# A transformer layer of 16 sequences: the last seven software-pipeline bodies in an order of their own, half of the last low parts on VectorE, x in a ring of three

**Profile.** The page is one execution under the profiler, slowest core; times in us unless marked ns, Lnnn a source line. Parts: engine busy times, 40 slices in busy tenths (PEclk is TensorE's granted clock), DMA queues, the critical chain, the costliest instruction groups (busy, mean ns, idle before and its releaser), DMA issues.

```text
span 715.9 us, 19138 instructions
## 1 busy us (share of the span) xinstructions
PE 657.8 (92%) x5940; PEld 555.0 (78%) x5940; DVE 589.1 (82%) x1559; ACT 555.4 (78%) x2458; POOL 575.9 (80%) x676
## 2 busy tenths in 40 slices
PE   3278898999999999999999999999999999999895
PEld 2166676888788788888888888888888888887774
DVE  6456666989898998999899999898999999896453
ACT  3266767988888897989888888899898989884332
POOL 5440337889797998999898989898989999888884
PEclk9999655999999999999999999999999999999999
DMA  4766668678777769696877777877879695804120
GB/s 156 189 144 153 147 156 220 173 183 213 194 205 212 194 159 250 157 242 178 226 191 201 209 206 202 224 201 204 214 180 228 175 261 142 223 21 151 59 81 15
DMA packets 193861, 127.78 MB, mean 178 GB/s; under 512 B 110640, under 2 KB 170720, under 8 KB 193632
## 3 DMA queue, kind: packets, MB, share of 16 engines
q1 hardware_dynamic: 193760, 126.56, 67.2%
HBM read 96.36 MB, written 30.17 MB: 177 GB/s over the span
## 4 chain that ended last, share of the span: by engine, by line
PE 54%; POOL 19%; issue 9%; ACT 6%; DVE 5%; DMA 4%; SPq 2%; POOLq 0%; DVEq 0%; ACTq 0%
PE ps_Y L1340 10%; PE ps_s L1272 10%; POOL xl L549 7%; PE ps_O L1295 6%; POOL xs L543 6%; ACT p L721 4%; PE ps_A L1210 3%; PE ps_B L1210 3%; PE ps_B L1212 3%; PE ps_B L1211 3%; PE ps_A L1212 3%; PE ps_A L1211 3%; POOL l_xn L512 2%; PE ps_M L1323 2%; DMA k<-k_scr 2%
## 5 line engine op out<-in xcount | busy, mean ns | idle before, releaser
L721 ACT ACTIVATE p<-ps_s,nmx 128x96 f32<-128x96 f32 x1024 | 330.6, 342 | 37.9 <-DVE nmx L922 35.1
L721 ACT ACTIVATION_READ_ACCUMULATOR p<-ps_s,nmx 128x1 f32 x1024 | 214.1, 209 | 0.0
L543 POOL TENSOR_TENSOR xs<-h,sbc 128x512 f32<-128x512 f32 x128 | 165.6, 1299 | 23.4 <-DMA sbc<-s_scr 23.4
L1272 PEld LDWEIGHTS ps_s<-k,q 128*128 128x128 f32 x1024 | 149.0, 210 | 45.4 <-ACT p L721 16.7
L1272 PE MATMUL ps_s<-k,q 128*128 128x96 f32 x1024 | 157.9, 293 | 27.2 <-DMA k<-k_scr 14.7
L549 POOL TENSOR_TENSOR xl<-xs,xh 128x512 fp32r<-128x512 f32 x128 | 163.4, 1282 | 20.0 <-ACT xh L743 20.0
L922 DVE TENSOR_REDUCE nmx<-ps_s 128x4 f32<-128x384 f32 x256 | 138.4, 550 | 40.4 <-PE ps_s L1272 40.1
L1340 PE MATMUL ps_Y<-w2s,g 128*128 128x128 f32 x1152 | 155.1, 280 | 0.6 <-DVE g L1028 0.6
L1340 PEld LDWEIGHTS ps_Y<-w2s,g 128*128 128x128 f32 x1152 | 142.6, 194 | 5.7 <-DVE g L1028 0.8
L939 DVE STREAM_TRANSPOSE pt<-p 128x384 f32<-128x384 f32 x256 | 136.8, 556 | 2.6 <-ACT p L721 1.5
L1019 DVE SCALAR_TENSOR_TENSOR th<-th,ps_A 128x512 f32<-128x512 f32 x144 | 97.5, 677 | 38.4 <-ACT th L764 37.5
(11 more groups left out here) (123 smaller groups left out, 919.2 us busy)
## 6 DMA issues: line engine op xcount, KB each, us to landing
sbc<-s_scr SPq DMA_DIRECT2D x64, 512.0 KB, 6.7
k<-k_scr SPq DMA_DIRECT2D x64, 384.0 KB
q<-q_scr SPq DMA_DIRECT2D x128, 96.0 KB
k<-k_scr SPq DMA_DIRECT2D x32, 336.0 KB
q_scr<-qh SPq DMA_DIRECT2D x32, 256.0 KB, 3.2
k_scr<-kh SPq DMA_DIRECT2D x32, 256.0 KB, 2.7
xt<-x SPq DMA_DIRECT2D x16, 256.0 KB, 3.0
q_scr<-ql SPq DMA_DIRECT2D x16, 256.0 KB, 3.4
```

Of the source, the lines that this page charges most:

```text
L543: nc.gpsimd.tensor_tensor(xs[:, n % 2], h2[:, par], sbc[:, n - 1], ALU.mult).then_inc(xs_d, 1)
L721: last = nc.scalar.activation(p[:, n % PRING, gg, :], ps_s[:, n % 2, MK * gg:MK * gg + MK], ACT.Exp, bias=nmx[:, n, gg:gg + 1], accum_out= ...
L1272: last = mm(ps_s[:, n % 2, MK * gg:MK * gg + MK], heads[:, h, gg, nl], k4[:, h, gg, :, MB * nl:MB * nl + MB], start=gg == 0, stop=gg == HG ...
```

**Timings so far.**

| What | Value |
|---|---|
| time, median of 3 runs | 716.45 us (716.29 to 718.61) |
| the profiled execution | 717.59 us, span 715.9 us |
| busy share PE, DVE, ACT, POOL | 92%, 82%, 78%, 80% |
| the chain that ended last, by engine | PE 54%, POOL 19%, issue 9%, ACT 6%, DVE 5%, DMA 4% |
| busy in 600 to 640 us (of 40): PE, DVE, ACT, POOL | 39.62, 35.11, 34.86, 34.74 us |
| busy in 640 to 680 us (of 40): PE, DVE, ACT, POOL | 36.66, 24.65, 18.63, 33.58 us |
| granted TensorE clock, 600 to 640, 640 to 680, 680 to 716 us | 1.00, 0.96, 0.96 |
| a low part xl on POOL, a product g on DVE, mean | 1,282 ns, 678 ns |

**Computes.**

```python
sa, ca, ga, sb, cb, gb = modulation of the sequence        # 128 numbers each
h = layernorm(x) * (1 + ca) + sa
x = x + ga * attention(h)        # 16 heads of 8, a window of 32 tokens to either side
h = layernorm(x) * (1 + cb) + sb
s = softmax(h @ gate_w.T)        # 8 experts, the best two are kept
out = shared_expert(h)           # silu(h @ w1s) * (h @ w3s) @ w2s
for e in range(8):               # he = h * (score of e if it was chosen, else 0)
    out += (silu(he @ w1[e]) * (he @ w3[e])) @ w2[e]
x = x + gb * out
```

**Change tried.** Bodies 0 to 4 and 12 to 18 are written out one call after another (`fill` and `drain`); bodies 5 to 11 keep the loop. In `drain` the order differs on all engines. For sequences 14 and 15 every second low part is made by VectorE with the same subtraction, and from the fourth expert of sequence 14 every second expert uses the two banks of the attention scores, free by then, instead of A and B. x lives in a ring of three tiles, to which the bias is added in place; the load of a tile waits for the residual that read it last, and x of sequence 1 is loaded earlier.

```diff
+STEADY = (5, 12)
+LATE = B - 2
+SPARE = 3
-        xt = sb("xt", [128, NQB, D])
-        xb = sb("xb", [128, 2, NQB, D])
+        xr = sb("xr", [128, 3, NQB, D])
...
+        def late(b, n):
+            return NX * (b - LATE) + n
+        def low_done(eng, b, n):
+            i = late(b, n)
+            if i >= 0 and i % 2 == 1:
+                eng.wait_ge(vl_d, (i + 1) // 2)
+            else:
+                eng.wait_ge(xl_d, NX * LATE + i // 2 + 1 if i >= 0 else NX * b + n + 1)
+        def banks(b, n):
+            i = late(b, n)
+            if i >= SPARE and i % 2 == 1:
+                return ps_s[:, 0], ps_s[:, 1]
+            return ps["A"][:], ps["B"][:]
+        def bank_user(b, n):
+            i = late(b, n)
+            return NX * b + n - (1 if i > SPARE else 0)
...
             def load_x(b):
-                if not seq_is(b, 0):
-                    sp.wait_ge(xb_d, b)
-                sp.dma_start(xt[:], ...).then_inc(x_in, 16)
+                if b >= 3:
+                    sp.wait_ge(x2_d, b - 2)
+                sp.dma_start(xr[:, b % 3], ...).then_inc(x_in[b % 3], 16)
...
+            def scaled_low(b, n, par):          # VectorE
+                dve.wait_ge(xh_d, NX * b + n + 1)
+                src = h2[:, par] if n == 0 else xs[:, n % 2]
+                nc.vector.tensor_tensor(xl[:, n % XRING], src, xh[:, n % XRING].bitcast(F32),
+                                        ALU.subtract).then_inc(vl_d, 1)
...
             def expert(b, n):                   # TensorE
-                pe.wait_ge(xl_d, NX * b + n + 1)
+                low_done(pe, b, n)
-                if n >= 1 or not first:
-                    pe.wait_ge(v_d, NX * b + n)
-                exact3(ps["A"][:], ...).then_inc(a_mm, 1)
-                if n >= 1 or not first:
-                    pe.wait_ge(g_d, NX * b + n)
-                exact3(ps["B"][:], ...).then_inc(b_mm, 1)
+                bank_a, bank_b = banks(b, n)
+                if late(b, n) == SPARE:
+                    pe.wait_ge(exp_d, NMB * B)
+                elif n >= 1 or not first:
+                    pe.wait_ge(v_d, bank_user(b, n))
+                exact3(bank_a, ...).then_inc(a_mm, 1)
+                if late(b, n) != SPARE and (n >= 1 or not first):
+                    pe.wait_ge(g_d, bank_user(b, n))
+                exact3(bank_b, ...).then_inc(b_mm, 1)
...
+            def drain():                        # TensorE, its end
...
+                router_t(14)
+                scores(15, 15)
+                values(15, 7)
+                values(15, 8)
+                expert(13, 6)
+                down(13, 4, 1)
+                down(13, 5, 0)
+                turn_sums(15)
+                expert(13, 7)
+                down(13, 6, 1)
+                expert(13, 8)
+                values(15, 9)
+                down(13, 7, 0)
+                expert(14, 0)
+                values(15, 10)
...
+                values(15, 15)
+                down(13, 8, 1)
+                expert(14, 1)
+                attn_out(15)
+                expert(14, 2)
+                down(14, 0, 0)
+                down(14, 1, 1)
+                down(14, 2, 0)
+                expert(14, 3)
+                flip(15, l2, ln2, "M0")
+                router(15, 1)
+                expert(14, 4)
+                expert(14, 5)
+                down(14, 3, 1)
+                router_t(15)
+                expert(14, 6)
+                down(14, 4, 0)
+                down(14, 5, 1)
+                expert(14, 7)
+                down(14, 6, 0)
+                expert(14, 8)
+                expert(15, 0)
+                down(14, 7, 1)
+                down(14, 8, 0)
+                expert(15, 1)
+                expert(15, 2)
+                down(15, 0, 1)
+                down(15, 1, 0)
...
+                expert(15, 7)
+                down(15, 5, 0)
+                expert(15, 8)
+                down(15, 6, 1)
+                down(15, 7, 0)
+                down(15, 8, 1)
...
+            def drain():                        # GpSimd, sequence 15
...
+                scaled(15, 1, 1)
+                scaled_low(15, 1, 1)
+                scaled(15, 2, 1)
+                scaled(15, 3, 1)
+                scaled_low(15, 3, 1)
+                scaled(15, 4, 1)
+                scaled(15, 5, 1)
+                scaled_low(15, 5, 1)
+                scaled(15, 6, 1)
+                scaled(15, 7, 1)
+                scaled(15, 8, 1)
+                scaled_low(15, 7, 1)
+                finish(14, 0)
+                finish(15, 1)
```

More of the change, by code:

```diff
@@ L231, in build, with pipeline @@
         block = ctx.enter_context(nc.Block())
-        def pipeline(eng, body):
-            for b in range(B + 3):
+        def pipeline(fill, body, drain):
+            fill()
+            for b in range(STEADY[0], STEADY[1]):
                 body(b, b % 2)
-        def has(b, back, first=0):
-            return not isinstance(b, int) or first <= b - back < B
+            drain()
+        def late(b, n):
[14 more added lines that the diff above has]
+            return NX * b + n - (1 if i > SPARE else 0)
         def seq_is(b, k):
-            return isinstance(b, int) and b == k
+            return b == k
         def upto(v):
-            return min(v, B) if isinstance(v, int) else v
+            return min(v, B)
         def col(tile, k, b):
@@ L448, in _, with fill @@
-            pipeline(sp, body)
+            def fill():
+                put_q(1, 1)
+                put_ql(1, 1)
+                put_k(1, 1)
+                put_kl(1, 1)
+                load_q(1, 0, 1)
+                load_k(1, 0, 1)
+                load_x(2)
+                load_ga(1)
+                load_bias(2)
+                put_sums(0)
+                load_q(1, 1, 1)
+                get_sums(0)
+                load_k(1, 1, 1)
+                put_q(2, 0)
+                put_ql(2, 0)
+                put_k(2, 0)
+                put_kl(2, 0)
+                load_q(2, 0, 0)
+                load_k(2, 0, 0)
+                put_scores(0)
+                load_x(3)
+                load_ga(2)
+                load_bias(3)
+                get_scores(0, 0)
+                get_scores(0, 1)
+                get_scores(0, 2)
+                get_scores(0, 3)
+                put_sums(1)
+                load_q(2, 1, 0)
+                get_sums(1)
+                load_k(2, 1, 0)
+                put_q(3, 1)
+                put_ql(3, 1)
+                put_k(3, 1)
+                put_kl(3, 1)
+                load_q(3, 0, 1)
+                load_k(3, 0, 1)
+                put_scores(1)
+                load_x(4)
+                load_ga(3)
+                load_bias(4)
+                get_scores(1, 0)
+                get_scores(1, 1)
+                get_scores(1, 2)
+                get_scores(1, 3)
+                put_sums(2)
+                load_q(3, 1, 1)
+                get_sums(2)
+                load_k(3, 1, 1)
+                put_q(4, 0)
+                put_ql(4, 0)
+                store(0)
+                load_gb(1)
+                put_k(4, 0)
+                put_kl(4, 0)
+                load_q(4, 0, 0)
+                load_k(4, 0, 0)
+                put_scores(2)
+                load_x(5)
+                load_ga(4)
+                load_bias(5)
+                get_scores(2, 0)
+                get_scores(2, 1)
+                get_scores(2, 2)
+                get_scores(2, 3)
+                put_sums(3)
+                load_q(4, 1, 0)
+                get_sums(3)
+                load_k(4, 1, 0)
+                put_q(5, 1)
+                put_ql(5, 1)
+                store(1)
+                load_gb(2)
+                put_k(5, 1)
+                put_kl(5, 1)
+                load_q(5, 0, 1)
+                load_k(5, 0, 1)
+                put_scores(3)
+                load_x(6)
+                load_ga(5)
+                load_bias(6)
+                get_scores(3, 0)
+                get_scores(3, 1)
+                get_scores(3, 2)
+                get_scores(3, 3)
@@ new lines, in drain @@
+            def drain():
+                put_sums(11)
+                load_q(12, 1, 0)
+                get_sums(11)
+                load_k(12, 1, 0)
+                store(9)
+                load_gb(10)
+                put_q(13, 1)
+                put_ql(13, 1)
+                put_k(13, 1)
+                put_kl(13, 1)
+                load_q(13, 0, 1)
+                load_k(13, 0, 1)
+                put_scores(11)
+                load_x(14)
+                get_scores(11, 0)
+                get_scores(11, 1)
+                get_scores(11, 2)
+                get_scores(11, 3)
+                put_sums(12)
+                load_q(13, 1, 1)
+                load_bias(14)
+                get_sums(12)
+                load_k(13, 1, 1)
+                store(10)
+                put_q(14, 0)
+                put_ql(14, 0)
+                load_gb(11)
+                put_k(14, 0)
```

(392 more changed lines are left out.)

2077 lines of the change are left out of this document (1672 added, 405 removed).

**Effect.** Faster: a run takes 1.2% less time than it did.

| What | Kernel before | Changed kernel |
|---|---|---|
| time, median | 717.24 us (716.29 to 718.61, 4 runs) | 709.74 us (707.55 to 711.58, 4 runs) |
| ratio, 95% interval | | 0.9881 (0.985 to 0.9911) |
| the profiled execution, its span | 717.59, 715.9 us | 709.88, 708.1 us |
| busy share PE, DVE, ACT, POOL | 92%, 82%, 78%, 80% | 92%, 84%, 78%, 80% |

The account below looks back on a forecast made before the run. GpSimd was taken to bound the last stretch, TensorE after the change: scores' turn at 668 to 670, about 27 us of work and a 10.4 us finish give 706, with stalls 708 to 709; predicted 708.5 us, 703.5 to 713.5.

Parts of the forecast that it names:

- Where the gain was looked for: The gain has to come from the last 75 us; little from the last seven bodies up to sequence 14's router.
- That the last stretch becomes TensorE's: Last stretch: GpSimd loses about 11 us of low parts, so TensorE, some 2.35 us per expert, should set the pace.
- The turn of the last scores at 668 to 670: Between the two routers TensorE's work is about 26.5 us instead of 32, moving ACT's score copy from 674.23 us.
- 27 and 10.4 us: After the scores' turn: four experts and six downs, then seven and six, about 27 us; unchanged finish 10.4 us.
- the 2 to 3 us allowed for stalls: Added to the 706 us without a stall, giving 708 to 709 us.
- the nine low parts, 11 us of GpSimd: Nine of eighteen low parts leave GpSimd, about 11 us, four and a half per sequence.
- the second pair of banks as a help: It takes away one expert's wait for the VectorE work of the expert before; no size given.
- it expected little of the new order: The last seven bodies up to sequence 14's router only get the same work in another order; little expected.
- GpSimd's 25.6 us as one operation after another: From 679.87 to 705.47 us GpSimd runs without pause for eight experts, some 2.53 us per copy and low part.
- room on VectorE: VectorE is busy for 16.43 of the last 36 us, so it has room for the moved low parts.

**Why the prediction was right, and which of its terms were not.**

**The main cause.** Two limits of nearly the same size stood over the last two sequences: GpSimd, which made a copy (1.3 us) and a low part (1.28 us) for each expert, and the one pair of PSUM banks, which let the next expert start only after three matmuls, tanh and th of the one before (2.31 us where it set the pace). Taking away one left the other: with half of the low parts on VectorE alone the time was 0.9987 of the kernel before, with the second pair of banks alone 0.9991, neither different from 1 within its interval. Both together, in the old order, gave 0.9945 (0.9917 to 0.9972). The new order of the instructions, with the x ring, gave about as much again: 0.9881 (0.985 to 0.9911) with all of it. The pace of TensorE through the nine experts of the last sequence follows: an expert began every 2.93 us before, 2.80 with the low parts alone, 2.97 with the second pair alone, 2.63 with both and 2.36 in the changed kernel. In the traces most of it lies in one place, the stretch from the first scaled copy of the last sequence to its last low part: 25.6 us before and 18.9 after, 6.7 of the 7.8 us by which the span is shorter.

**Where the gain was looked for: right.** The prediction said that it has to come from the last 75 us and expected little from what lies ahead. TensorE's transpose of the router's scores of sequence 14, some 67 to 74 us from the end, came at 641.90 us before and 641.11 after; 7.0 of the 7.8 us lie behind it.

**That the last stretch becomes TensorE's: right, just.** TensorE's two experts and two down products took 4.57 us, GpSimd's two copies, a wait and a low part 4.54, and from 682.93 to 703.28 us the trace shows one gap of TensorE, of 0.30 us. The prediction had 4.7 us for TensorE.

**The turn of the last scores at 668 to 670: too early.** ACT copied the transposed scores of the last sequence at 672.01 us. The forecast was worked out as TensorE's bare work between the two routers, 26.5 us. Measured were 30.6 from transpose to transpose, against 32.0 before. TensorE still waited there, 0.81 us for th, 0.67 and 0.39 us for g, 0.87 us for the router's input, 0.30 us for the router's weights. A sum of work is a floor, and this stretch has a chain of layernorm, router and softmax of its own in it.

**From there to the end: 27 and 10.4 us forecast, 36.1 together measured.** The turn came 2 to 4 us late, the rest was 1.3 us short of its 37.4, and the 2 to 3 us allowed for stalls covered the late turn, though TensorE had nearly no stall behind it. The sum was also made of places in the trace, so it gives a span; the time of the same execution was 1.7 us longer (717.59 against 715.9 us), which the forecast did not add. The mechanism at the end was the forecast one. That 708.5 us came so near to 709.74 is in part luck: errors of a few us in both directions nearly cancelled. The last 10.4 us were called unchanged and were 11.6, because TensorE now ends 6.8 us after the last low part instead of 5.6.

**What the two devices are worth: wrong in the reasoning.** The prediction took the nine low parts, 11 us of GpSimd, as the gain and the second pair of banks as a help, and it expected little of the new order. It also read GpSimd's 25.6 us as one operation after another for eight experts. Eight copies and eight low parts at 2.53 us are 20.2 us; the rest were two more operations and four waits of 0.74 us for ACT, and the waits are the order's matter. The low parts alone gave nothing. And with the new order and the second pair, but all low parts on GpSimd, that stretch took 21.0 us instead of 25.6 (ratio 0.9941): the order had moved the last sum of the sequence before and one low part out of it, and it puts two copies behind each other, so that ACT's rounding of the first runs under the second. The kernel before waited 0.74 us for that rounding four times in that stretch. That kernel lost its time between the two routers instead, 35.7 us against 30.6, by an estimate some 3.2 us of it through a lower clock (0.50 from 670 to 676 us).

**The order costs without the second pair of banks.** With the new order, VectorE's low parts and only one pair of banks the kernel took 1.008 times the kernel before: the order starts two experts in a row, and TensorE's first matmul of an expert waited 10.1 us in all for th (the first step of VectorE's work on the expert before) after 640 us. So the three parts of the change aren't three gains to be added.

**What the prediction left out: the clock.** In the kernel before the granted clock was 0.79 and 0.64 from 667 to 673 us, behind the waits for the layernorm of the last sequence, and two down products took 3.02 us instead of 1.85. In the changed kernel it was 1.00 from 640 to 700 us. The old order with both devices (VectorE's low parts and the second pair) has the fall too, 0.81 and 0.62 from 670 to 676 us, so part of what the order earned may be the clock. Ten matmuls whose results nothing reads, put into those waits of the kernel before, kept the clock at 1.00 and brought the transpose of the last scores 1.2 us closer to the one before; the time was 0.9986 (0.9963 to 1.001), so a gain at the end isn't shown.

**What stays open.** The order was not taken apart on the chip: which of its moves earns the 0.6% between both devices in the old order and the changed kernel was not tried. The traces show two places: in the old order ACT rounds the eighth expert's copy only after the tanh of the seventh, so GpSimd waits 1.68 us and TensorE 0.96, and the changed kernel has no such wait there; and between the two routers 1.7 us go, with the fall of the clock. With the new order and the second pair but all low parts on GpSimd the median was 3.6 us shorter and the trace 0.9 us, so that kernel's gain is not fully located. The x ring was not tried alone. In the trace it shows no gain: the first router's scores are copied at 103.51 us instead of 102.88.

**What to carry to other kernels.**

Where an engine's chain and a wait for a buffer take nearly the same time per step, ask what the next limit is before relieving the first; here two changes, neither of which gave anything measurable alone, gave 0.55% together. When an engine hands a value to another and needs it back, start the next independent piece in between: with all low parts on GpSimd, two copies in a row hid a wait of 0.74 us that one copy at a time showed. Here an order that issues two steps in a row needed two buffers; without them the kernel was 0.8% slower than the one before the change.

**What the runs showed of the hardware.**

VectorE's subtraction of two SBUF tiles took 0.68 to 0.71 us three times and 1.09 to 1.60 us six times. Three of the nine in the changed kernel (start, length, instruction):

```profile
652.58 1.60 DVE L1831 TENSOR_TENSOR xl<-xs,xh 128x512 fp32r<-128x512 f32 x1
...
668.09 0.69 DVE L1831 TENSOR_TENSOR xl<-xs,xh 128x512 fp32r<-128x512 f32 x1 [0.24 <-ACT xh L1196]
...
683.09 1.11 DVE L1831 TENSOR_TENSOR xl<-xs,xh 128x512 fp32r<-128x512 f32 x1
```

The one at 668.09 ran while GpSimd was idle. Those at 652.58 and 683.09 began under a GpSimd operation that ended at 653.64 and 683.66, and each ended 0.54 us after that, as if it had got to its data only then; so did the other four long ones, within 0.01 us. The products g, which read one operand from PSUM, took 0.65 to 0.69 us throughout. The Trainium skill, GPSIMD Engine Reference, section "Specifications", lists GpSimd's SBUF interfaces as shared with VectorE, with contention for VectorE instructions that have two SBUF inputs; the trace agrees, with 0.69 us against 1.11 and 1.60. GpSimd paid as well: a copy that began under such a subtraction took 1.53 us instead of 1.30. So a low part moved to VectorE cost it 0.7 to 1.6 us, 1.1 us in the middle, where the forecast had taken room on VectorE for granted.
